# Layer 1's score rows through two PSUM banks from item 102 on, and ACT's copy of scores moved to the front of the last attention stage

**Profiler page.** How to read it: one execution, slowest core, us unless ns; L and a number is a source line. 1 busy time by engine, 2 the same in 40 slices (tenths; PEclk the granted TensorE clock), 3 DMA queues, 4 the chain that set the end, 5 groups by cost and what they waited for, 6 DMA issues and landing times. The chain is left out here.

```text
span 2847.5 us, 46376 instructions
## 1 busy us (share of the span) xinstructions
PE 2147.5 (75%) x11968; PEld 1448.4 (51%) x11968; DVE 2112.5 (74%) x8381; ACT 1584.4 (56%) x3472; POOL 1823.4 (64%) x1780
## 2 busy tenths in 40 slices
PE   4667778778776777676777777776666777889998
PEld 3445556545554555554555555554444555544443
DVE  3454566565698888978899887889876777767776
ACT  2344545545565555565566565555445566656665
POOL 0166667777777777777777777777772122356776
PEclk8678788888788877988888898878877888899999
DMA  3033333333333333333333333333331100000000
GB/s 70 26 97 90 93 94 108 107 105 99 102 102 104 104 104 105 103 101 98 100 104 102 106 104 95 96 102 102 103 105 40 62 2 3 1 1 4 8 4 8
DMA packets 91897, 217.90 MB, mean 77 GB/s; under 512 B 37664, under 2 KB 40891, under 8 KB 91397
## 3 DMA queue, kind: packets, MB, share of 16 engines
q0 software_dynamic: 73728, 201.42, 24.4%
q1 hardware_dynamic: 17503, 13.49, 1.9%
q10 hardware_dynamic: 422, 0.16, 0.0%
HBM read 210.35 MB, written 1.53 MB: 74 GB/s over the span
## 5 line engine op out<-in xcount | busy, mean ns | idle before, releaser
L1854 POOL DMA_INDIRECT arena<-in_tables,idx x1536 | 1506.1, 981 | 653.9 <-issue 451.9
L1104 ACT ACTIVATE arena<-arena,vals 125x128 f32<-125x128 f32 x1536 | 462.8, 390 | 7.4 <-ACTq L931 4.6
L724 PE MATMUL psum<-arena,ident 125*125 125x128 f32 (+1 forms) x2624 | 392.8, 311 | 3.5 <-PEq L721 3.3
L724 PEld LDWEIGHTS psum<-arena,ident 125*125 125x125 f32 x2624 | 355.0, 202 | 42.8 <-issue 25.1
L1569 DVE CUSTOM_DVE_ANT_0 arena<-arena,xn 125x128 f32<-125x128 f32 x1536 | 340.8, 286 | 44.4 <-DMA arena<-in_tables,idx 41.0
L548 PEld LDWEIGHTS psum<-ident,att 125*125 125x125 f32 x1560 | 271.7, 231 | 179.5 <-issue 168.2
L524 PE MATMUL psum<-QK,q_slot 128*125 128x512 f32 x384 | 261.1, 768 | 106.7 <-PEq L523 106.5
L971 ACT ACTIVATE att<-att,negmax 125x746 f32<-125x746 f32 x144 | 131.7, 914 | 359.9 <-ACTq L970 356.9
L1870 POOL TENSOR_TENSOR att<-att 128x500 f32<-128x500 f32 x192 | 238.4, 1245 | 110.9 <-POOLq L1869 110.1
L1829 DVE TENSOR_TENSOR att<-psum,arena 128x1000 f32<-128x1000 f32 x192 | 229.0, 1198 | 101.4 <-DVEq L1828 100.5
L566 PE MATMUL psum<-att,v_b 125*17 125x125 f32 x3120 | 275.0, 305 | 38.0 <-PEq L561 37.9
(11 more groups left out here) (199 smaller groups left out, 3585.8 us busy)
## 6 DMA issues: line engine op xcount, KB each, us to landing
arena<-in_tables,idx POOLq DMA_INDIRECT x1536
q_slot<-QK SPq DMA_DIRECT2D x336, 7.8 KB
arena<-in_W SPq DMA_DIRECT2D x2, 2048.0 KB, 10.1
arena<-in_x SPq DMA_DIRECT2D x5, 186.5 KB
stage<-in_mask SPq DMA_DIRECT2D x1, 793.5 KB
q_slot<-qk_late SPq DMA_DIRECT2D x48, 7.8 KB
pkwq<-in_pkwq SPq DMA_DIRECT2D x1, 512.0 KB, 13.0
pkkeys<-in_pkkeys SPq DMA_DIRECT2D x1, 512.0 KB, 13.7
```

The lines of the kernel that those rows point to most:

```text
L724: ins = pe.matmul(sum_bank[:, 0:C * w], ident[0:ROWS, 0:ROWS], G[0:ROWS, c, r:r + w, C:2 * C] if w > 1 else G[0:ROWS, c, r, C:2 * C], star ...
L1104: ins = act.activation(up, up, ACT.Copy, scale=vals[:, k:k + 1])
L1854: pool.indirect_dma_start(out=G[:, c, r, :], out_offset=None, in_=t["tables"], in_offset=bass.IndirectOffsetOnAxis(ap=idx[p][:, k:k + 1], ...
```

**Old kernel.**

| what | before |
|---|---|
| median of 3 runs | 2846.11 us (2845.34 to 2851.12) |
| the profiled execution | 2849.33 us, span 2847.5 us |
| mean granted TensorE clock | 0.845 of full speed |
| PE, DVE, ACT, POOL busy | 75%, 74%, 56%, 64% of the span |
| last gather of POOL, by the slices and windows | about 2160 us |
| last attention stage | DVE's first max 2241.5 us, its last 2482.6 us |

**Reference program.**

```python
q, k, v = (to_heads(q), to_heads(k), to_heads(v))
logit = jnp.einsum('bmd,bld->bml', qd * scale, kd)
_, idx = lax.top_k(logit, topk)                    # topk = 16 of 746
k_sel = jax.vmap(lambda kk, ii: kk[ii])(k, idx)
v_sel = jax.vmap(lambda vv, ii: vv[ii])(v, idx)
aw = jnp.einsum('bmd,bmkd->bmk', q * scale, k_sel)
aw = jax.nn.softmax(aw, axis=-1)
out = jnp.einsum('bmk,bmkd->bmd', aw, v_sel)
```

**Change tried.** Four edits. From item 102 on, the second part of a row goes to the neighbouring bank (1, or 7), so that PE writes both parts together ahead of its transposes, without waiting for ACT in between; before item 102 it waits once until the late items have left bank 1. ACT copies such a row in one instruction of 746 columns, ahead of the move of transposes, where before it made two copies around that move. In the last stage ACT copies the scores of item n+1 right after the second exponential of item n-1; before, it did so last, after the exponential of item n, the work between items and the move of transposes. A semaphore counts the exponentials, so that the copy does not overwrite a row that is still read.

```diff
         LATE = 1
+        WHOLE = 102
+
+        def whole(n):
+
+            return n >= WHOLE
...
                 lhsT = q_slot[tile % 2][:, ROWS * (n % H):ROWS * (n % H + 1)]
-                if not alone(n):
+                if n == WHOLE:
+                    pe.wait_ge(late_free, 1)
+                if not whole(n):
                     pe.wait_ge(s_half, 1)
                     pe.sem_inc(s_half, -1)
-                pe.matmul(bank[s1_banks(n) + alone(n)][0:ROWS, 0:T_REAL - 512], lhsT, KT[:, 512:T_REAL],
+                pe.matmul(bank[s1_banks(n) + whole(n)][0:ROWS, 0:T_REAL - 512], lhsT, KT[:, 512:T_REAL],
                           start=True, stop=True).then_inc(s_ready, 1)
...
             def tick1(n, k):
-                split = n + 1 < D_ITEMS
+                split = n + 1 < D_ITEMS and not whole(n + 1)
                 if split:
                     scores1_part(n + 1, 0)
-                elif n + 1 == D_ITEMS:
+                elif n + 1 <= D_ITEMS:
                     scores1(n + 1)
...
                 act.activation(pr[n % 3][:, 0:T_REAL], s1[n % 2][:, 0:T_REAL], ACT.Exp,
-                               bias=negmax[:, n % 3:n % 3 + 1], scale=SCALE1)
+                               bias=negmax[:, n % 3:n % 3 + 1], scale=SCALE1).then_inc(e_ready, 1)
...
-                if n + 1 == D_ITEMS:
+                if n >= -1 and whole(n + 1):
                     copy_scores(n + 1)
                 elif n >= -1:
                     copy_part_scores(n + 1, 0)
                 if n >= 1:
                     move(1, n - 1)
-                if -1 <= n < D_ITEMS - 1:
+                if n >= -1 and not whole(n + 1):
                     copy_part_scores(n + 1, 1)
...
                 if D_ITEMS < n <= ITEMS1:
                     exp_rest(n - 1)
+                if D_ITEMS < n and n + 1 < ITEMS1:
+                    act.wait_ge(e_ready, n - D_ITEMS)
+                    copy_scores(n + 1)
                 if n < ITEMS1:
                     exp_all_alone(n)
...
                 if D_ITEMS < n:
                     move(1, n - 2)
-                if n + 1 < ITEMS1:
+                if n == D_ITEMS:
                     copy_scores(n + 1)
```

**Forecast.** DVE was taken to pace the last attention stage, and POOL's gathers the stretch from item 102 to the last gather. Gains of 13 + 5 = 18 us gave 2828 us, range 2814 to 2843.

**Effect.** Change in run time: -0.78%.

The changed kernel took 2829.22 us (2827.97 to 2832.48), the kernel before 2848.61 us (2845.34 to 2853.43), medians of four executions each; three of those of the kernel before are the ones given ahead. The medians differ by 19.4 us. The ratio is 0.9922, 95% interval [0.9902, 0.9942]: faster, by about 22 us (16.5 to 27.9). It isn't the quotient of the two medians, which is 0.9932 and lies inside the interval.

What follows compares the result with a forecast made beforehand.

Steps and rivals of the forecast that it cites:

- Last stage, 13 us forecast: Last attention stage: copying scores earlier in ACT's order wins 13 of the 22.9 us DVE's first max waited.
- the part reserved for PE: Last attention stage: not all 22.9 us come back, since PE at low clock is near the bound; 13 us taken.
- The way to slower: Last stage: move of transposes 0.79 us later per item, up to 16 us added if PE bounds, about 2860 us; slower 0.06.
- Ahead of the last gather: Item 102 to the last gather, about 2160 us: POOL's gathers pace the kernel, so nothing is won.
- Behind the last gather, 5 us forecast: Last gather up to 2241 us: PE no longer waits for ACT's first copy; 5 of 8.9 us of DVE waits won.
- The step that failed: Behind the last gather: PE's wait for ACT's first copy held up the sums for which DVE waited 5.63 us.

**Why the prediction was right, and the step that was not.**

**The main cause.** In the last attention stage DVE sets the pace, and it stood idle because ACT came late to copy scores that PE had long written: ahead of DVE's eight longest waits they had been whole 1.8 to 5.3 us before ACT began to copy them. The copy stood behind ACT's tile work (the copy of a finished tile, its square root, the gates) and behind its move of transposes. The change puts the copy ahead of both. With this reordering alone the stage from DVE's first max of item 144 to that of item 191 fell from 241.1 to 227.0 us and the kernel ran at 0.9934 of its time [0.9919, 0.9948]; the whole change gave 0.9922 [0.9902, 0.9942] and a stage of 227.8 us.

The stage is 217 to 221 us plus what DVE waits ahead of its first max, in every order that was run:

| ACT's order in the last stage | stage, us | DVE's waits ahead of its first max, us | difference | granted clock |
|---|---|---|---|---|
| before: exponential, tile work, move, copy | 241.1 | 22.9 | 218.2 | 0.85 |
| the same, rows through two banks from item 102 | 243.0 | 22.4 | 220.6 | 0.85 |
| exponential, move, copy, tile work | 255.9 | 37.1 | 218.8 | 0.84 |
| exponential, tile work, copy, move | 230.7 | 14.0 | 216.7 | 0.83 |
| exponential, copy, tile work, move | 226.7 | 8.5 | 218.2 | 0.87 |
| copy, exponential, tile work, move | 227.0 | 8.7 | 218.3 | 0.90 |
| the same, rows through two banks (the full change) | 227.8 | 9.4 | 218.4 | 0.91 |

**Not the clock.** TensorE's granted clock was higher in the stage after the change, and PE's busy time was less (in turn a window of the kernel before, of the full change, and of the kernel that has copy and move exchanged and nothing else):

```profile
2245.00:2488.00 243.00, 188.05 (x1209) 132.40 (x1209) 195.44 (x385) 163.44 (x219) 76.89 (x47) 0.85 0.03 12
```

```profile
2237.00:2466.00 229.00, 174.32 (x1196) 122.13 (x1194) 195.45 (x385) 159.38 (x218) 76.86 (x47) 0.91 0.04 16
```

```profile
2240.00:2480.00 240.00, 197.67 (x1240) 136.39 (x1238) 197.39 (x391) 167.25 (x223) 78.61 (x48) 0.83 0.04 15
```

(The columns are the window, its length, the busy time of PE, PEld, DVE, ACT and POOL, the granted clock, the DMA share and GB/s.) A higher clock is thus another possible cause of the gain. The orders that were run speak against it: with copy and move exchanged the stage was 10.4 us shorter at a clock of 0.83, and the shortest stage of all, 226.7 us, ran at 0.87. For the last 4 us of the gain the clock rose together with the order, so a part of them may be the clock's.

**Last stage, 13 us forecast: right in kind and size, the size in part by luck.** The prediction read from DVE's 22.9 us of waits, beside a copy that itself never waited (0.0 us), that the order of ACT and not PE was to blame, and took 13 us of them as recoverable because PE is close to the bound where its clock is low. Waits fell by 13.5 us, the stage by 13.3 us (14.1 us with the reordering alone). Of the 9.4 us that stayed, only 3.9 us are the part reserved for PE: these waits of DVE end 0.2 us after a copy that, itself held up by PE, began late. The other 5.4 us are waits of 0.44 or 0.54 us whose copy had ended 1.0 us or more before. Waits like these stand at mostly the same items in every order of ACT that was run (4.1 us before the change, 3.2 to 5.4 us in the others), and what ends them is not shown. So about 19 of the 22.9 us stood behind late copies and 15 of them came back; that the stage fell by almost exactly 13 us owes something to the other waits, which the forecast did not know of.

**Which of the things ahead of the copy.** The prediction named the exponential, the move and the finished tiles together. The runs part them. The exponential does not matter: with the copy right behind it the stage takes 226.7 us, ahead of it 227.0 us. Past the move alone, the stage takes 230.7 us, 10.4 us less than before; past the tile work too, it loses about 4 us more. Past the tile work alone, with the copy still behind the move, the stage grew to 255.9 us.

**The way to slower did not come.** Feared was that the move of transposes, 0.79 us later per item, holds PE up. In the full change ACT's move waited 2.8 us in all for transposes (10.7 before) and PE's transposes waited 10.2 us (11.4 before).

**Ahead of the last gather nothing was forecast, and no gain is shown.** Between item 104 and the last gather the traces differ by 2.9 us, but the kernels with rows through one bank, alike up to item 143, differ among themselves by 4.7 us there (309.8 to 314.5 us).

**Behind the last gather, 5 us forecast: the size is open, and one step failed.** With the two banks alone, ACT's last stage left in its old order, the kernel ran at 0.9981 of its time [0.9972, 0.9991], which is 2.6 to 8.0 us and holds the 5. The stretch from the last gather to item 144 took 78.2 and 80.6 us in the two kernels that differ up to item 143 by the two banks alone, against 81.2 to 83.8 us in the five with one bank: about 3 us. The step that failed is where the 5 us were to come from. The prediction counted on the 5.63 us for which DVE waited for the last sums of the product-key memory, since PE waited for ACT's first copy in the middle of a row ahead of those sums. That wait of PE was 0.39 us there:

```profile
2189.10 0.63 PE L530 MATMUL psum<-QK,q_slot 128*125 128x234 f32 x2 [0.39 <-PEq L529]
...
2190.41 3.76 PE L724 MATMUL psum<-arena,ident 125*125 125x128 f32 x32
```

With it gone, DVE's wait stayed (5.92 us). PE no longer stands at the scores, but at the values of a tile's first item, whose bank ACT frees only behind the exponential: 2.58 us. The sums did start earlier, 2.39 us after the start of that exponential instead of 3.76 us, but they ran at a granted clock of 0.68 instead of 1.00 and took 5.42 instead of 3.76 us. In one execution of a kernel that also copies the finished tile ahead of the exponential, DVE's wait was 2.54 us, but half of that fall is the clock, which stood at 1.00 there. The gain came with the smaller waits around it: DVE's waits for scores fell from 6.3 to 3.5 us in all, and that for the turned row of the last projection from 1.55 to 0.19 us.

With one bank PE waited 21.6 us between last gather and item 144 ahead of second parts of rows, and in the full change that wait is gone; but 17.4 us of waiting appear ahead of first parts (3.7 before). That fits with 21.6 us of PE's waits having been worth only a few us. The Trainium skill, PSUM — Partial Sum Buffer, "Summary: rules for kernel authors", advises to give a reader of PSUM another bank than the one a running matmul writes. No run here tests the collision that this guards against; the figures above are what it cost PE, in this kernel, to take turns with ACT in one bank.

**The sum.** 2828 us was forecast and 2829.22 us measured. The fall was 19.4 us by the medians and about 22 us by the ratio [16.5, 27.9], where 18 were forecast; stage and tail in the traces give 13.3 + 3.8 = 17.1 us, and the rest is of the size by which equal code differs from one execution to the next. That the absolute time came within 1.2 us is partly luck, since the kernel before itself had medians of 2846.11, 2848.61, 2853.81 and 2855.58 us in different sets of executions.

**What to carry to other kernels.**

Where one engine sets the pace, look at the feeder's instruction just ahead of its longest waits: a copy that never waits itself (0.0 us) but is waited for (22.9 us) is late by order, and the first thing to try is to put it ahead of work in that queue that serves somebody else. Which of that work it passes matters: past the move alone the stage won 10.4 us, past both 14.1 us, and past the tile work alone it lost 14.8 us, since the work that was put off may be what the third engine needs to release the wait that is left. Before a wait is counted as a gain, look how long the instruction that is to go really waited just ahead of it (here 0.39 us against 5.63). Taking a wait from an engine that isn't the bound is worth what it lets through, here 2.6 to 8.0 us for 21.6 us of waits.

**What was not expected of the hardware.**

- The clock decided a detail that looked like a matter of order: the same 32 sums took 3.76 us at a granted clock of 1.00, 4.68 us at 0.79 and 5.42 us at 0.68. In both kernels with rows through two banks and the old tile copy the clock fell just there, and in none of the five with one bank, where the sums took 3.76 us each and DVE still waited 5.6 to 6.0 us; why, the runs don't show.
- A table load of ACT cost nothing beside its own 1.28 us. In the last stage one began 0.02 us after the copy before it had ended (2298.54), and the exponential after it began at 2299.85 us, 0.01 us behind its end. All 54 loads of the kernel before took 1283 ns, and the next instruction began 11 or 12 ns after each.
